# Two-layer attention and mixture-of-experts kernel: experts' rows written by token index, a combining stage that reads blocks, and operand stacks of 128 rows

**Profile.** The page is one execution under the profiler, slowest core; times in us unless marked ns, Lnnn a source line. Parts: engine busy times, 40 slices in busy tenths (PEclk is TensorE's granted clock), DMA queues, the critical chain, the costliest instruction groups (busy, mean ns, idle before and its releaser), DMA issues. The chain is left out here.

```text
span 1285.2 us, 22869 instructions
## 1 busy us (share of the span) xinstructions
PE 963.6 (75%) x6036; PEld 766.2 (60%) x6066; DVE 729.4 (57%) x2261; ACT 486.0 (38%) x1008; POOL 442.8 (34%) x472
## 2 busy tenths in 40 slices
PE   2929999998306999963670898888714999999883
PEld 2816777775203676652550676666503888888782
DVE  3525566664403666647762657788543666666554
ACT  1411444445002444420110254445403666767530
POOL 1053011001171111126516212433542566666643
PEclk9965999999657999987885589999956999999997
DMA  5857978872272112124454857774116666666154
GB/s 187 301 159 131 218 159 171 206 182 82 61 284 66 65 62 65 53 84 146 155 189 94 165 110 139 200 160 142 66 47 186 207 195 211 198 207 203 62 186 152
DMA packets 133488, 191.32 MB, mean 149 GB/s; under 512 B 15217, under 2 KB 111161, under 8 KB 130353
## 3 DMA queue, kind: packets, MB, share of 16 engines
q1 hardware_dynamic: 115728, 155.44, 45.4%
q0 software_dynamic: 10240, 27.53, 6.2%
q10 hardware_dynamic: 7456, 7.61, 1.7%
HBM read 109.65 MB, written 80.87 MB: 148 GB/s over the span
## 5 line engine op out<-in xcount | busy, mean ns | idle before, releaser
L864 DVE TENSOR_REDUCE neg_max<-ps_s 128x2 f32<-128x512 f32 x256 | 171.5, 686 | 111.9 <-PE ps_s L700 110.3
L1010 ACT ACTIVATE probs<-ps_p 128x512 f32<-128x512 f32 x256 | 150.5, 597 | 194.7 <-PE ps_p L729 191.2
L700 PE MATMUL ps_s<-k_stack,q_stack 65*128 65x256 f32 x512 | 140.2, 375 | 62.9 <-DMA q_stack<-qd 55.8
L729 PE MATMUL ps_p<-q_stack,k_stack 67*128 67x256 f32 (+1 forms) x512 | 131.4, 343 | 0.0
L700 PEld LDWEIGHTS ps_s<-k_stack,q_stack 65*128 65x128 f32 x512 | 101.9, 222 | 46.7 <-issue 28.9
L2114 POOL DMA_INDIRECT expert_parts<-ye,sum_row x96 | 104.8, 1092 | 25.1 <-issue 25.1
L729 PEld LDWEIGHTS ps_p<-q_stack,k_stack 67*128 67x128 f32 (+1 forms) x512 | 104.4, 204 | 11.8
L1226 POOL TENSOR_TENSOR m_rstd<-m_var,minus_half 128x2 f32<-128x2 f32 x16 | 11.4, 714 | 262.7 <-DVE m_var L1220 262.7
L1664 ACT ACTIVATE ht<-ps_m0ht,m_ln 128x128 f32<-128x128 f32 x160 | 60.3, 457 | 71.7 <-PE ps_m0ht L1635 71.7
L1627 PE MATMUL ps_m0h<-m_w,xgt 128*128 x160 | 76.9, 604 | 0.7 <-ACT xgt L1657 0.4
L245 PE MATMUL ps_k<-ctx,wk 128*128 128x256 f32 x128 | 39.0, 459 | 50.4 <-ACT wk L461 23.1
(11 more groups left out here) (271 smaller groups left out, 2505.6 us busy)
## 6 DMA issues: line engine op xcount, KB each, us to landing
m_w<-in_m_w SPq DMA_DIRECT2D x96, 256.0 KB, 3.5
k_stack<-kd SPq DMA_DIRECT2D x96, 128.0 KB, 4.0
q_stack<-qd SPq DMA_DIRECT2D x96, 128.0 KB, 5.6
slots_in<-zero_row SPq DMA_DIRECT2D x8, 1360.0 KB, 8.8
xe<-slots_in SPq DMA_DIRECT2D x32, 272.0 KB, 2.6
kd<-k_parts SPq DMA_DIRECT2D x32, 256.0 KB, 3.0
vd<-v_ones SPq DMA_DIRECT2D x16, 512.0 KB, 3.9
qd<-q_parts SPq DMA_DIRECT2D x32, 256.0 KB, 2.5
```

Of the source, the lines that this page charges most:

```text
L700: last = nc.tensor.matmul(bank[:, qt], QS[u][0:ROW_PAD + 1, n, qt * P:(qt + 1) * P], KS[u][0:ROW_PAD + 1, n], start=not masked, stop=not m ...
L729: last = nc.tensor.matmul(bank[:, kt], KS[u][0:rows, h, kt * P:(kt + 1) * P], QS[u][0:rows, h], start=in_rows and not masked, stop=not mas ...
L864: nc.vector.tensor_reduce(NMAX[u][:, :, n], ps_s[n % 2][:], AX.X, ALU.max, negate=True).then_inc(reduced, 1)
L1010: nc.scalar.activation(PT[:, h % NP], ps_p[h % 2][:], ACT.Exp).then_inc(probs_done, 1)
```

**Timings so far.**

- median of 3 runs: 1281.63 us (1277.23 to 1282.59)
- profiled execution: 1287.27 us, of which its span 1285.2 us
- PE busy: 963.6 us (75% of the span)
- DVE busy: 729.4 us (57%)
- ACT busy: 486.0 us (38%)
- POOL busy: 442.8 us (34%)
- mean granted PE clock: 0.874 of full speed

**Computes.**

```python
x = x + xattn0(layernorm(x), ctx)   # 16 heads of 16, key mask, biases
x = x + moe0(layernorm(x))          # 8 experts, top 2, H = 512
x = x + xattn1(layernorm(x), ctx)   # 16 heads, no mask, scores / sqrt(256)
x = x + moe1(layernorm(x))          # 32 experts, top 4 within 4 of 8 groups
# moe0, for each token row xf:
gates = softmax(xf @ gate_w); topw, topi = top_k(gates, 2); topw /= topw.sum()
h = gelu(_ln(xf @ w1[e] + b1[e], ln1_g[e], ln1_b[e]))
y = h @ w2[e] + b2[e]
out = sum_e combine[e] * y[e]
out = _ln(out + xf, ln_g, ln_b)     # (z - mean) * rsqrt(var + eps) * g + b
```

**Change tried.**

**Stacks.** `KS` and `QS` get all 128 rows. DVE sets the key stacks to 1.0 and POOL sets the query stacks to 0.0, the first buffer in two halves of the heads and the second whole; SP's first loads wait for their half alone. `score` multiplies 65 rows in layer 0 and 128 in layer 1; the second product multiplies 128 rows in both.

**First attention and placing.** POOL adds `ln_b` to the residual, one operation per batch (`shift_x`). The normed rows in `xn_all` become 272 wide: column 256 carries the token number (less `EMPTY + 1`), column 257 a mark that tells the second choice by comparison with the tile's expert. The scatter (now L1605) moves these wider rows.

**First experts.** ACT's store is gone. DVE works out a target row per slot (`target`, two operations of 128x1), and POOL sends the tile into `parts0`, whose row is the token, plus N for the second choice (`send`: an operation of 1x1 and an indirect transfer); slots that hold no token point out of bounds and are skipped.

**Combining.** `parts0` is read by SP in 256 KB blocks, two per batch, into four batch buffers; the gathers are gone. Norm, scale, add and shift become `center` and `add`. The query norm (`norm_on_act`) and the value copies of layer 1 move from DVE to ACT. Lags become `LAG_ADD, LAG_CENTER = 2, 1`, and PE makes a batch's queries two steps behind its keys in place of three.

```diff
-    KS = [p.sb(f"k_stack{l}{u}", [STACK, H, S], fp32r) for u in (0, 1)]
-    QS = [p.sb(f"q_stack{l}{u}", [STACK, H, S], fp32r) for u in (0, 1)]
+    KS = [p.sb(f"k_stack{l}{u}", [P, H, S], fp32r) for u in (0, 1)]
+    QS = [p.sb(f"q_stack{l}{u}", [P, H, S], fp32r) for u in (0, 1)]
...
-            nc.gpsimd.memset(QS[0][32:64].bitcast(fp32), 0.0).then_inc(first_set, 1)
-            nc.gpsimd.memset(QS[0][ROW_PAD:STACK].bitcast(fp32), 0.0).then_inc(first_set, 1)
-            nc.gpsimd.memset(KS[0][ROW_PAD:STACK].bitcast(fp32), 1.0).then_inc(first_set, 1)
-            nc.gpsimd.memset(QS[1][32:64].bitcast(fp32), 0.0).then_inc(stacks_set, 1)
-            nc.gpsimd.memset(QS[1][ROW_PAD:STACK].bitcast(fp32), 0.0).then_inc(stacks_set, 1)
-            nc.gpsimd.memset(KS[1][32:64].bitcast(fp32), 0.0).then_inc(stacks_set, 1)
-            nc.gpsimd.memset(KS[1][ROW_PAD:STACK].bitcast(fp32), 1.0).then_inc(stacks_set, 1)
-            pool.wait_ge(first_set, 4)
-            pool.wait_ge(stacks_set, 4)
+            for heads in (slice(0, HH), slice(HH, H)):
+                nc.gpsimd.memset(QS[0][:, heads].bitcast(fp32), 0.0).then_inc(q_rows_set, 1)
+            nc.gpsimd.memset(QS[1][:].bitcast(fp32), 0.0).then_inc(q_rows_set, 1)
+            pool.wait_ge(q_rows_set, 3)
...
-            sp.wait_ge(first_set, 4)
-            load(0, 0, 0)
-            load(0, 0, 1)
+            if l == 0:
+                sp.dma_start(R.shift[:], across_partitions(p.dram["m0_ln_b"], D)).then_inc(R.shift_loaded, 16)
+            for part in (0, 1):
+                sp.wait_ge(q_rows_set, part + 1)
+                sp.wait_ge(k_rows_set, part + 1)
+                load(0, 0, part)
             load_v(0, 0)
-            sp.wait_ge(stacks_set, 4)
+            sp.wait_ge(q_rows_set, 3)
+            sp.wait_ge(k_rows_set, 3)
             load(1, 1, 0)
...
+                rows = ROW_PAD + 1 if in_rows else P
...
-                rows = STACK if in_rows else ROW_PAD + 1
                 for kt in range(TB):
-                    last = nc.tensor.matmul(bank[:, kt], KS[u][0:rows, h, kt * P:(kt + 1) * P], QS[u][0:rows, h],
+                    last = nc.tensor.matmul(bank[:, kt], KS[u][:, h, kt * P:(kt + 1) * P], QS[u][:, h],
...
-            nc.vector.memset(KS[0][32:64].bitcast(fp32), 0.0).then_inc(first_set, 1)
+            for heads in (slice(0, HH), slice(HH, H)):
+                nc.vector.memset(KS[0][:, heads].bitcast(fp32), 1.0).then_inc(k_rows_set, 1)
+            nc.vector.memset(KS[1][:].bitcast(fp32), 1.0).then_inc(k_rows_set, 1)
...
+    def shift_x(self, pool, r):
+
+        at = self.X[:, bass.ds(r * TB, TB), :]
+        self.nc.gpsimd.tensor_tensor(at, at, self.shift[:].unsqueeze(1).broadcast_to([P, TB, D]), ALU.add).then_inc(self.x_shifted, 1)
...
+            def target(j, u):
+
+                dve.wait_ge(x_loaded[u], use_of(j, u, NB) * 16 + 16)
+                if not isinstance(j, int) or j >= NB:
+                    dve.wait_ge(y_sent[u], use_of(j, u, NB) * 16)
+                nc.vector.tensor_scalar(later[:, u:u + 1], xg[u][:, D + 1:D + 2], TEF[:, bass.ds(j, 1)], float(N),
+                                        ALU.is_equal, ALU.mult).then_inc(row_made, 1)
+                dve.wait_ge(row_made, j * 2 + 1 + 2 * NB)
+                nc.vector.scalar_tensor_tensor(row[:, u:u + 1], xg[u][:, D:D + 1], float(EMPTY), later[:, u:u + 1], ALU.add, ALU.add)\
+                    .then_inc(row_made, 1)
+
+            dve.sem_inc(row_made, 2 * NB)
+            in_steps(dve, TILES0, [(LAG_NORM, norm), (LAG_UP, stats), (LAG_NORM, target), (LAG_DOWN, bias_y)], NB)
...
-            in_steps(pool, TILES0, [(LAG_UP, inverse)], NB)
+            def send(j, u):
+                pool.wait_ge(row_made, j * 2 + 2 + 2 * NB)
+                pool.wait_ge(y_biased, j + 3)
+                one = c["minus_half"][0:1, 0:1]
+                if not isinstance(j, int) or j > 0:
+                    pool.wait_ge(held, j)
+                nc.gpsimd.tensor_tensor(row_hold[:, u:u + 1], one, one, ALU.mult).then_inc(held, 1)
+                nc.gpsimd.indirect_dma_start(c["parts0"], bass.IndirectOffsetOnAxis(ap=row[:, u:u + 1], axis=0), ys[u][:], None,
+                                             bounds_check=K0 * N - 1, oob_is_err=False).then_inc(y_sent[u], 16)
+
+            in_steps(pool, TILES0, [(LAG_UP, inverse), (LAG_STORE, send)], NB)
...
+            def load_parts(b):
+                if b >= NB:
+                    sp.wait_ge(used, (b - NB + 1) * TB)
+                for k in range(K0):
+                    at = k * N + b * S
+                    sp.dma_start(yk[b % NB][:, k], c["parts0"][at:at + S].rearrange("(t p) d -> p t d", p=P)).then_inc(y_loaded[b % NB], 16)
+
+            for b in range(NB - 1):
+                load_parts(b)
+            for s in range(B + 4):
+                if s < B:
+                    kv.load(sp, s, s % 2)
+                if s + NB - 1 < B:
+                    load_parts(s + NB - 1)
+                if 1 <= s <= B:
+                    kv.store(sp, s - 1, (s - 1) % 2)
+                if s >= 4:
+                    q.store(sp, s - 4, s % 2)
...
+            for s in range(B + 2):
+                if s >= 2:
+                    q.norm_on_act(act, s - 2, s % 2)
+                if s < B:
+                    kv.high(act, s, s % 2)
+                if s >= 2:
+                    q.copy(act, s - 2, s % 2)
+                    q.high(act, s - 2, s % 2)
...
-            def norm(t):
+            def center(t):
+                u = t % NF
+                dve.wait_ge(aggregated, t + 1)
+                nc.vector.scalar_tensor_tensor(f[u][:], f[u][:], mv[:, u, 0:1], gain[:], ALU.subtract, ALU.mult).then_inc(centered, 1)
+
+            def add(t):
+                u = t % NF
+                dve.wait_ge(centered, t + 1)
                 dve.wait_ge(rstd_done, t + 1)
-                nc.vector.tensor_scalar(f[t % NF][:], f[t % NF][:], mv[:, t % NF, 0:1], rs[:, t % NF:t % NF + 1],
-                                        ALU.subtract, ALU.mult).then_inc(normed, 1)
-
-            def scale(t):
-                dve.wait_ge(normed, t + 1)
-                nc.vector.tensor_tensor(f[t % NF][:], f[t % NF][:], gb[0][:], ALU.mult).then_inc(scaled, 1)
-
-            def add(t):
-                dve.wait_ge(scaled, t + 1)
-                nc.vector.tensor_tensor(f[t % NF][:], f[t % NF][:], X[:, t], ALU.add).then_inc(added, 1)
-
-            def shift(t):
-                dve.wait_ge(added, t + 1)
-                nc.vector.tensor_tensor(X[:, t], f[t % NF][:], gb[1][:], ALU.add).then_inc(done, 1)
+                nc.vector.scalar_tensor_tensor(X[:, t], f[u][:], rs[:, u:u + 1], X[:, t], ALU.mult, ALU.add).then_inc(done, 1)
...
-            stages = [(0, weigh), (LAG_NORM, norm), (0, weigh_second), (LAG_NORM, scale), (1, stats), (LAG_NORM, add), (1, aggregate),
-                      (LAG_NORM, shift), (1, variance), (LAG_NORM, new_stats)]
+            stages = [(0, weigh), (LAG_ADD, add), (0, weigh_second), (LAG_CENTER, center), (0, stats), (LAG_ADD, new_stats),
+                      (0, aggregate), (0, variance)]
```

More of the change, by code:

```diff
@@ L265, in high @@
         ins.then_inc(self.high_done, 1)
+        if self.l == 1:
+            act.wait_ge(self.ones, 4)
+            act.wait_ge(self.projected, b * 2 + 2 + 4)
+            for t in range(TB):
+                ins = nc.scalar.activation(self.vv[u][:, t, :, 0:DH], self.ps_v[u][:, t].rearrange("p (h e) -> p h e", h=H), ACT.Copy)
+            ins.then_inc(self.v_emptied, 1)
     def low(self, dve, b, u):
@@ L327, in invert, with norm_on_act @@
             .then_inc(self.rstd_done, 1)
+        if self.l == 1:
+            pool.wait_ge(self.rstd_done, n)
+            self.nc.gpsimd.tensor_tensor(self.nshift[:, at], self.nmean[:, at], self.rstd[:, at], ALU.mult).then_inc(self.nshift_done, 1)
+    def norm_on_act(self, act, b, u):
+        act.wait_ge(self.xt_done, b + 1)
+        act.wait_ge(self.nshift_done, b + 1)
+        for t in range(TB):
+            tile = b * TB + t
+            ins = self.nc.scalar.activation(self.xn[u][:, t], self.X[:, tile], ACT.Identity,
+                                            scale=self.rstd[:, tile:tile + 1], bias=self.nshift[:, tile:tile + 1])
+        ins.then_inc(self.xn_done, 1)
     def norm(self, dve, b, u):
@@ L1570, in experts_first @@
     NB = 4
-    xg = [p.sb(f"xg{u}", [P, D], fp32) for u in range(NB)]
+    TEF = c["tile_expert_f"]
+    xg = [p.sb(f"xg{u}", [P, D + EXT], fp32) for u in range(NB)]
+    later = p.sb("part_later", [P, NB], fp32)
+    row = p.sb("part_row", [P, NB], int32)
+    row_hold = p.sb("part_hold", [1, NB], fp32)
     xt = [p.sb(f"xgt{u}", [P, KT, P], fp32) for u in (0, 1)]
@@ L1585, in experts_first @@
     x_loaded = [p.sem(f"xg_loaded{u}") for u in range(NB)]
-    y_stored = [p.sem(f"yg_stored{u}") for u in range(NB)]
+    y_sent = [p.pool_dma_sem(f"yg_sent{u}") for u in range(NB)]
+    row_made, held = p.sem("part_row_made"), p.sem("part_held")
```

(12 more changed lines are left out.)

152 lines of the change are left out of this document (80 added, 72 removed).

**Forecast.** PE was taken to bound the first attention and first experts, while no engine filled the combining block. Terms -14.5 - 5.5 + 1.1 + 1.4 - 37 = -54.5 us gave a span of 1230.7, a median of 1227, range 1208 to 1249.

**After the run.** Faster: a run takes 2.7% less time than it did.

The changed kernel took **1249.03 us** (median of 4 runs, 1236.93 to 1252.27) against 1282.11 for the kernel before (4 runs, 1277.23 to 1283.48). The ratio is **0.9726, 95% interval 0.9684 to 0.9769**: faster by 2.7%. The forecast was 1227 with a range of 1208 to 1249. So the direction was right, the time lies on the upper edge of the range, and the gain is 33 us where 54.5 was summed. The profiled execution took 1250.2 us, its span 1248.5.

A forecast was written before the change was run, and what follows sets the result against it.

The forecast's parts named there:

- Attention starts: Head of both attentions: first loads wait for DVE's half alone; -14.5 us together, bounds -15 and -8.
- Combining: Combining block: a batch takes 7.0 us for 10.9, the stage 82 us; -37 us, bounds -44 and -19.
- rival C: Combining block paced by PE at low clock or by transfers; about 1245 us, chance 17%.
- Placing and block end: Four small DVE operations ahead of the slots, +1.1 us; last landing at the first experts' end, +1.4 us.
- 128 rows: Both attentions' products: fuller rows may let PE's clock rise sooner; -3.5 us in the first, -2 in the second.
- Rival B: Both attentions: the clock does not heed rows, so the 5.5 us stay; 1233 us, chance 25%.
- -3.5**, bounds 0 and -6 for the first: First attention: the clock rises some 7 us of low clock sooner and half of that is gained.
- First experts: First experts' loop: the removed store, target operations and row transfers cost 0 in a period of 4.1 us.
- they fit in that wait: First experts: DVE's two 128x1 operations, 0.15 to 0.2 us each, are covered by `bias_y`'s 1.10 us wait for PE.
- The price that I had written beside it: First experts: if PE's product were early, the two DVE operations would cost 0.35 x 40 = 14 us.
- Rival D: First experts paced by row transfers' landing, if over 4.2 us; 1253 us at a landing of 5.5, chance 6%.

The follow-up runs named there:

- e7_values: The changed kernel with layer 1's value copies back on DVE in the combining block; 1256.39 us (1 run).
- e2_attention: The kernel before with the attention's edits alone, without the shift of the residual; 1263.30 us, ratio 0.9857.
- e1_rows: The changed kernel with the attention products' rows as before (65 and 67), stacks still set whole; 1253.33 us, ratio 0.9773.
- e5_fill: The changed kernel with the zero fill of the second experts' slots moved from the first attention into the first experts' loop; 1242.86 us, ratio 0.9681.
- e9_eight: The changed kernel with one DVE operation for the target row and eight buffers per kind in the first experts' loop; 1232.58 us (1 run).
- e10_eight_all: The changed kernel with one target-row operation, zero fill in the experts' loop, epsilon on POOL and eight buffers per kind; 1227.73 us, ratio 0.9577.
- e8_all: The changed kernel with one target-row operation, zero fill in the experts' loop and epsilon on POOL, four buffers kept; 1234.68 us, ratio 0.9625.
- e4_twice: The changed kernel with the two small target-row operations on DVE done twice; 1267.39 us (1 run).

**Why the prediction was right in direction and short in size.**

**Attention starts**: as summed. Summed -7.25 and -7.2, measured -7.75 and -7.2; DVE's set operation over 128 x 2048 took 1.76 us where 1.74 was taken.

**Combining**: as summed. The stage took 82.4 us from its first instruction, where 82 was summed: 6.0 to the first weighing for 6.5, 54.6 to the last statistics for 56, and a tail of 21.8 for 19.7, because the last batch's query goes over ACT (summed 12 us to the last query part, measured 14.0). Neither the transfers, which reached 328 GB/s from 601 to 613 us, nor PE's clock, at 1.00 there, paced it; e7_values shows that DVE did. So rival C did not come.

**Placing and block end**: the four small operations cost about the +1.1 that was summed: from DVE's last addition to the residual to the first scatter it takes 19.6 us in the changed kernel, 18.6 in e2_attention, which lacks the four, and 18.9 in the kernel before. From the last `bias_y` to the combining block's first instruction it takes 5.8 us for 2.95, that is +2.9 where +1.4 was summed (bounds 1 and 3).

**128 rows**: the mechanism was right and e1_rows shows it. Rival B, that the clock does not heed rows, fell. The rule that I cited from the Trainium skill ("TensorE: Matmul & The Clock Gate", "What's actually happening"), by which the clock follows how busy PE has been, does not agree with these rows: 29.3 of 31.0 us busy at 0.50 with 65 and 67 rows, against a rise after 19.9 us, with 17.3 of the first 19.0 busy, with 128. The size failed twice. The second attention gained 8.5 us for a summed 2 (half a microsecond beyond the bound of 8), but by e1_rows the rows gave only 3.0 of them. In the first it is nothing: the step "**-3.5**, bounds 0 and -6 for the first" took PE's time as the stage's time, and the faster PE ran into a transfer that stood behind the fills. e5_fill's stretch of 248.7 us is 2.4 under that of before, the number that was summed (-3.5 + 1.1); as no run takes the fills out of the kernel before, that agreement proves nothing of the term.

**First experts**: the step that failed is "they fit in that wait". The prediction had named its own test, the experts' 173.6 us stretched by over 5; the window is 186.0 us. I read an idle of 1.10 us ahead of `bias_y` that the profile puts down to PE, and spent 0.35 us of it. Of that idle DVE needed 0.7 to 0.8 us itself, as its "issue" rows show; what was free was 0.3 to 0.4, and the two operations, with the wait between them and their own issue, take from 484.04 (the variance's end) to 484.65. The price that I had written beside it, 14 us if there was no cover, came nearer (9.9), but it had no chance of its own and was none of the rivals. The other 5 us come from a wait that I did not see, SP's load behind the row number while the loop fills; with eight buffers it went, and the stretch with it (5.9 us in e9_eight, 7.0 in e10_eight_all). Rival D, the landing, did not come (median 2.5 us where I took 3.0 to 3.5). In e8_all DVE did wait for landings, at no cost to the period.

That the median fell on the edge of the range was luck: the upper part of the range was there for C and D, and neither came. The traces differ by 36.7 us where 54.5 were summed. Of the 17.8 between, the experts took 15.3 and the first attention 8.5 (6.1 for a summed -2.4), the combining block's tail, the stretch ahead of it and the second experts some 4; the second attention gave back 6.5 and the rest some 4.

**What to carry to other kernels.**

An idle time that a profile puts down to another engine is not free room: look at the tiles in which that engine was early, and take off what the waiting engine still idles there on its own issue. When an edit makes the bounding engine faster, ask at once which transfer it then meets, and what stands ahead of that transfer in its queue. A wait added to a pipelined loop must be followed through the filling too, where the lag between its two ends is fully exposed. And a wait that goes with an edit is no proof that it was the pace: compare the period.

**What the runs showed of the hardware.**

- PE's granted clock (0.50, that is 1.2 GHz, to 1.00, 2.4 GHz) rose 18 to 23 us after an attention's first product with 96 or 128 rows in ten kernels, and 27 to 36 us after it with 65 and 67 in two. In the first attention the scores had 65 rows throughout, and the rise came 3 to 6 us after the first product of 96 or 128 rows in the shifted scores (17.2 us in). In the changed kernel's second attention the scores had 128 rows from the start, and the clock still stood at 0.50 for 18.0 us, PE busy for 14.0 of them.
- A set operation costs by columns, not partitions: 128 x 4096 took 3.47 us on DVE and 3.51 on POOL, as 32 x 4096 had (3.47 and 3.50).
- Three of the ten kernels with 96 or 128 rows (e4_twice, e7_values, e9_eight) had a second attention of 270 to 274 us where the others with 128 rows had 261 to 263, with the same code. In each of the three an idle time of DVE, 7.5, 7.0 and 6.1 us, lies there that the trace ascribes to nothing it shows. What it is stays open, and it makes single totals hard to compare: 8 us on either side.
